# The last tile of a gated cross-attention kernel in two halves of 256 columns, with its sum on VectorE and its norm weight applied ahead of the root

### What does this kernel compute?

```python
memory_proj = jnp.einsum('bme,de->bmd', memory, W_mem)          # 16 x 375 x 512
scores = jnp.einsum('bnd,bmd->bnm', hidden_states, memory_proj) / jnp.sqrt(jnp.float32(D))
attn = jax.nn.softmax(scores, axis=-1)
memory_context = jnp.einsum('bnm,bmd->bnd', attn, memory_proj)
gate_input = jnp.concatenate([hidden_states, memory_context], axis=-1)
gate = jax.nn.sigmoid(jnp.einsum('bnf,df->bnd', gate_input, W_gate) + b_gate)
fused = hidden_states + gate * memory_context
var = jnp.mean(jnp.square(fused), axis=-1, keepdims=True)
out = fused * jax.lax.rsqrt(var + EPS) * norm_w
```

### What does the change do?

The context of tile 13 is made in two halves of 256 columns, each in a PSUM bank of its own, and bias, tanh, gate, sum and square follow by halves. The sum with x moves from GpSimd to VectorE. The square leaves two partial sums, which GpSimd adds in two small instructions. The norm weight is multiplied in ahead of the root's arrival, into the other `gated` buffer, and then the left half is multiplied by the root on VectorE and stored through the SP queue, the right half on ScalarE and stored through ScalarE's queue. The other 13 tiles are unchanged.

```diff
@@ -25,6 +25,8 @@
 SCORE_SCALE = float(D) ** -0.5
 EPS = 1e-6
 WARM_UP = 8
+LAST = T - 1
+HALF = D // 2
 
 QUERIES_OF = {2: 1, 6: 2, 8: 3}
 SPARE_LOGIT = {1: 0, 2: 0, 3: 1}
@@ -89,6 +91,8 @@
         aT_hi = sb("aT_hi", [P, KE, RING], F32R)
         aT_lo = sb("aT_lo", [P, KE, RING], F32R)
         sq_sum = sb("sq_sum", [P, T])
+        sq_half = sb("sq_half", [P, 2])
+        mean_left = sb("mean_left", [P, 1])
         mean = sb("mean", [P, T])
         rstd = sb("rstd", [P, T])
 
@@ -139,6 +143,15 @@
 
         def ring(b):
             return slice(N * b % RING, N * b % RING + N)
+
+        logit_half_ok, tanh_half, ctx_half, gated_half, fused_half, scaled_half, sq_half_made, sum_made = (
+            sem(n) for n in ("logit_half_ok", "tanh_half", "ctx_half", "gated_half", "fused_half", "scaled_half",
+                             "sq_half_made", "sum_made"))
+        left_made, right_made, stored_left, stored_right = (
+            sem(n) for n in ("left_made", "right_made", "stored_left", "stored_right"))
+        halves = (slice(0, HALF), slice(HALF, D))
+        last_ctx = (p_ctx[LAST % 2], p_ctx[1 - LAST % 2])
+        last_scaled = gated[:, 1 - LAST % 2]
 
         block = ctx.enter_context(nc.Block())
 
@@ -208,9 +221,11 @@
                     store(before)
                     if before + XN < T:
                         load_rows(before + XN)
-            store(T - 1)
+            sp.wait_ge(left_made, 1)
+            sp.dma_start(out[LAST, :, halves[0]], x_nat[:, LAST % XN, halves[0]]).then_inc(stored_left, 16)
             for s in range(XN):
-                sp.wait_ge(stored[s], 16 * len(range(s, T, XN)))
+                sp.wait_ge(stored[s], 16 * len(range(s, LAST, XN)))
+            sp.wait_ge(stored_left, 16)
 
         @block.tensor
         def _(pe):
@@ -342,6 +357,15 @@
                     mm = three(p_ctx[t % 2][:, :], aT_hi[:, e, cols], aT_lo[:, e, cols], wc_hi[:, e], wc_lo[:, e],
                                e == 0, e == KE - 1)
                 mm.then_inc(ctx_made, 1)
+
+            def last_context():
+                cols = slice(P * LAST % RING, P * LAST % RING + P)
+                pe.wait_ge(gated_made, LAST)
+                for h, half in enumerate(halves):
+                    for e in range(KE):
+                        mm = three(last_ctx[h][:, half], aT_hi[:, e, cols], aT_lo[:, e, cols],
+                                   wc_hi[:, e, half], wc_lo[:, e, half], e == 0, e == KE - 1)
+                    mm.then_inc(ctx_half, 1)
 
             pe.wait_ge(warm_ok, 1)
             for _ in range(WARM_UP):
@@ -375,7 +399,10 @@
                     queries(QUERIES_OF[b], 1)
                 if t is not None:
                     logits_from_a(t)
-                    context(t)
+                    if t < LAST:
+                        context(t)
+                    else:
+                        last_context()
 
         @block.scalar
         def _(act):
@@ -431,6 +458,16 @@
                 act.wait_ge(fused, t + 1)
                 nc.scalar.activation(gated[:, t % 2], x_nat[:, t % XN], ACT.Square,
                                      accum_out=sq_sum[:, t:t + 1]).then_inc(sq_made, 1)
+
+            def last_tanh(h):
+                act.wait_ge(logit_half_ok, h + 1)
+                nc.scalar.activation(gated[:, LAST % 2, halves[h]], gated[:, LAST % 2, halves[h]], ACT.Tanh, scale=0.5)\
+                    .then_inc(tanh_half, 1)
+
+            def last_square(h):
+                act.wait_ge(fused_half, h + 1)
+                nc.scalar.activation(gated[:, LAST % 2, halves[h]], x_nat[:, LAST % XN, halves[h]], ACT.Square,
+                                     accum_out=sq_half[:, h:h + 1]).then_inc(sq_half_made, 1)
 
             for k in (0, 1):
                 act.dma_start(x_raw[:, 0, k], xT[0, :, k]).then_inc(ld_x0[k], 16)
@@ -482,9 +519,20 @@
                     high_q(QUERIES_OF[b], 1, p_logit[SPARE_LOGIT[QUERIES_OF[b]]])
                 for g, half in HIGH_X_AT.get(b, ()):
                     high_x(g, half)
-                if t is not None:
+                if t == LAST:
+                    last_tanh(0)
+                    last_tanh(1)
+                elif t is not None:
                     tanh(t)
-            square(T - 1)
+            last_square(0)
+            last_square(1)
+            act.wait_ge(scaled_half, 2)
+            act.wait_ge(rstd_made, T)
+            nc.scalar.activation(x_nat[:, LAST % XN, halves[1]], last_scaled[:, halves[1]], ACT.Copy,
+                                 scale=rstd[:, LAST:T]).then_inc(right_made, 1)
+            act.wait_ge(right_made, 1)
+            act.dma_start(out[LAST, :, halves[1]], x_nat[:, LAST % XN, halves[1]]).then_inc(stored_right, 16)
+            act.wait_ge(stored_right, 16)
 
         @block.vector
         def _(dve):
@@ -552,6 +600,32 @@
                 dve.wait_ge(rstd_made, t + 1)
                 nc.vector.scalar_tensor_tensor(out=x_nat[:, t % XN], in0=x_nat[:, t % XN], scalar=rstd[:, t:t + 1],
                                                in1=bw[:, 1], op0=ALU.mult, op1=ALU.mult).then_inc(out_made, 1)
+
+            def last_bias(h):
+                if h == 0:
+                    dve.wait_ge(logit_made, T)
+                    dve.wait_ge(sq_made, LAST - 1)
+                nc.vector.tensor_tensor(gated[:, LAST % 2, halves[h]], p_logit[LAST % 2][:, halves[h]],
+                                        bw[:, 0, halves[h]], ALU.add).then_inc(logit_half_ok, 1)
+
+            def last_gate(h):
+                dve.wait_ge(tanh_half, h + 1)
+                dve.wait_ge(ctx_half, h + 1)
+                nc.vector.scalar_tensor_tensor(out=gated[:, LAST % 2, halves[h]], in0=gated[:, LAST % 2, halves[h]],
+                                               scalar=1.0, in1=last_ctx[h][:, halves[h]], op0=ALU.add,
+                                               op1=ALU.mult).then_inc(gated_half, 1)
+
+            def last_fuse(h):
+                dve.wait_ge(ld_xn[LAST % XN], 16 * (LAST // XN + 1))
+                dve.wait_ge(gated_half, h + 1)
+                nc.vector.tensor_tensor(x_nat[:, LAST % XN, halves[h]], x_nat[:, LAST % XN, halves[h]],
+                                        gated[:, LAST % 2, halves[h]], ALU.add).then_inc(fused_half, 1)
+
+            def last_scale(h):
+                dve.wait_ge(fused_half, h + 1)
+                dve.wait_ge(sq_made, LAST)
+                nc.vector.tensor_tensor(last_scaled[:, halves[h]], x_nat[:, LAST % XN, halves[h]],
+                                        bw[:, 1, halves[h]], ALU.mult).then_inc(scaled_half, 1)
 
             nc.vector.memset(warm[:, :], 1.0 / D).then_inc(warm_ok, 1)
             nc.vector.memset(probs[:, :, M:], 0.0).then_inc(padded, 1)
@@ -610,10 +684,20 @@
                     low_q(QUERIES_OF[b], 1, p_logit[SPARE_LOGIT[QUERIES_OF[b]]])
                 if before is not None:
                     output(before)
-                if t is not None:
+                if t == LAST:
+                    last_bias(0)
+                    last_bias(1)
+                elif t is not None:
                     add_bias(t)
-            gate_context(T - 1)
-            output(T - 1)
+            for h in (0, 1):
+                last_gate(h)
+                last_fuse(h)
+            last_scale(0)
+            last_scale(1)
+            dve.wait_ge(scaled_half, 1)
+            dve.wait_ge(rstd_made, T)
+            nc.vector.tensor_scalar(x_nat[:, LAST % XN, halves[0]], last_scaled[:, halves[0]], rstd[:, LAST:T], None,
+                                    ALU.mult).then_inc(left_made, 1)
 
         @block.gpsimd
         def _(pool):
@@ -650,8 +734,15 @@
                     root(before)
                 for g, k in LOW_X_AT.get(b, ()):
                     low_x(g, k)
-            fuse(T - 1)
-            root(T - 1)
+            pool.wait_ge(sq_half_made, 1)
+            nc.gpsimd.tensor_scalar(mean_left[:, :], sq_half[:, 0:1], 1.0 / D, EPS, ALU.mult, ALU.add)\
+                .then_inc(sum_made, 1)
+            pool.wait_ge(sum_made, 1)
+            pool.wait_ge(sq_half_made, 2)
+            nc.gpsimd.tensor_scalar(mean[:, LAST:T], sq_half[:, 1:2], 1.0 / D, mean_left[:, 0:1], ALU.mult, ALU.add)\
+                .then_inc(mean_made, 1)
+            pool.wait_ge(mean_made, T)
+            nc.gpsimd.tensor_tensor(rstd[:, LAST:T], mean[:, LAST:T], neg_half[:, :], ALU.pow).then_inc(rstd_made, 1)
 
 
 _INS = ["x", "ctx_1024", "L0_xattn_W_mem", "L0_xattn_W_gate", "L0_xattn_b_gate", "L0_xattn_norm_w"]
```

### Where does the old version spend its time?

One profiled execution on the slowest core, in us unless ns is written; L12 is line 12 of the kernel. 1 busy time (PEld: TensorE's weight loads), 2 busy tenths in 40 slices (PEclk: granted clock), 3 DMA queues, 4 the chain that ended last, 5 costly groups with the idle time before them and its releaser, 6 DMA issues.

```text
span 160.8 us, 2270 instructions
## 1 busy us (share of the span) xinstructions
PE 151.9 (95%) x808; PEld 131.8 (82%) x808; DVE 92.2 (57%) x168; ACT 66.2 (41%) x139; POOL 47.9 (30%) x61
## 2 busy tenths in 40 slices
PE   7999999999999999999999999999999999999910
PEld 7888988898888888899897997898988887888800
DVE  0878899761775756154466638365565655624411
ACT  3767777352362515361561523251515152322130
POOL 1000005940662753074057500050404031313140
PEclk9999999999999999999999999999999999999995
DMA  5999999910272639461163521851817121010101
GB/s 153 372 399 411 414 402 394 412 68 0 71 260 95 230 82 372 168 217 42 50 205 136 181 80 65 253 200 65 256 72 259 65 67 52 19 47 18 65 0 65
DMA packets 11098, 27.27 MB, mean 170 GB/s; under 512 B 1232, under 2 KB 2256, under 8 KB 11088
## 3 DMA queue, kind: packets, MB, share of 16 engines
q1 hardware_dynamic: 10800, 26.68, 45.9%
q10 hardware_dynamic: 288, 0.46, 0.8%
HBM read 23.46 MB, written 3.67 MB: 169 GB/s over the span
## 4 chain that ended last, share of the span: by engine, by line
PE 95%; DVE 1%; POOL 1%; issue 0%; ACT 0%; POOLq 0%; ACTq 0%; DVEq 0%
PE p_logit L218 14%; PE p_logit L220 14%; PE p_logit L219 14%; PE p_aT L307 13%; PE p_ctx L219 4%; PE p_ctx L218 4%; PE p_ctx L220 4%; PE p_scores L283 4%; PE p_scores L285 3%; PE p_scores L290 3%; PE p_probsT L297 3%; PE p_scores L348 2%; PE p_q L218 2%; PE p_q L219 2%; PE p_q L220 2%; PE p_ctx L265 1%
## 5 line engine op out<-in xcount | busy, mean ns | idle before, releaser
L636 POOL TENSOR_TENSOR wg<-wg 128x512 f32<-128x512 f32 x14 | 18.0, 1288 | 59.6 <-DVE wg L547 59.4
L630 POOL TENSOR_TENSOR x_lo<-x_raw,x_hi 128x448 fp32r<-128x448 f32 x12 | 18.9, 1591 | 36.0 <-ACT x_hi L383 36.0
L307 PEld LDWEIGHTS p_aT<-wq,mem_n 128*128 128x128 f32 x192 | 23.8, 191 | 1.2 <-issue 0.2
L218 PE MATMUL p_logit<-wg_hi,x_hi 128*128 128x512 f32 x56 | 24.4, 435 | 0.2 <-issue 0.2
L307 PE MATMUL p_aT<-wq,mem_n 128*128 128x112 f32 x192 | 23.8, 274 | 0.0
L428 ACT ACTIVATE wg<-wg 128x512 f32<-128x512 f32 x14 | 8.8, 631 | 35.6 <-DVE wg L542 35.6
L220 PE MATMUL p_logit<-wg_lo,x_hi 128*128 128x512 f32 x56 | 22.1, 395 | 0.0
L219 PE MATMUL p_logit<-wg_hi,x_lo 128*128 128x512 f32 x56 | 21.8, 390 | 0.0
L493 DVE TENSOR_TENSOR mem_t_lo<-mem_t,mem_t_hi 128x752 fp32r<-128x752 f32 x16 | 15.0, 940 | 10.5 <-ACT mem_t_hi L383 10.4
L401 ACT ACTIVATE probs<-p_scores,neg_max 112x375 f32<-112x375 f32 x16 | 9.2, 575 | 23.2 <-DVE neg_max L519 23.2
L547 DVE SCALAR_TENSOR_TENSOR wg<-wg,p_ctx 128x512 f32<-128x512 f32 x14 | 9.6, 689 | 12.7 <-PE p_ctx L220 7.3
(11 more groups left out here) (87 smaller groups left out, 284.8 us busy)
## 6 DMA issues: line engine op xcount, KB each, us to landing
mem_n<-memN SPq DMA_DIRECT2D x16, 384.0 KB, 6.3
mem_t<-memT SPq DMA_DIRECT2D x16, 376.0 KB, 4.0
wg<-xN SPq DMA_DIRECT2D x14, 256.0 KB, 2.7
out<-wg SPq DMA_DIRECT2D x14, 256.0 KB, 2.0
x_raw<-xT SPq DMA_DIRECT2D x3, 896.0 KB, 12.3
wg<-w_gateT SPq DMA_DIRECT2D x4, 512.0 KB, 7.4
wq<-w_mem SPq DMA_DIRECT2D x4, 128.0 KB, 3.9
wc<-w_memT SPq DMA_DIRECT2D x1, 512.0 KB, 10.6
```

The lines of the kernel that those rows point to most:

```text
L218: pe.matmul(out, w_hi, m_hi, start=first, stop=False)
L307: mm = pe.matmul(p_aT[:, e * N:(e + 1) * N], mem_n[:, b % GROUP, t * E + e * P:t * E + (e + 1) * P], probsT[:, b % 2, t * N:(t + 1) * N], ...
L630: nc.gpsimd.tensor_tensor(x_lo[:, k, cols], x_raw[:, g % 2, k], f32(x_hi[:, k, cols]), ALU.subtract).then_inc(xs_lo_ok, 1)
L636: nc.gpsimd.tensor_tensor(x_nat[:, t % XN], x_nat[:, t % XN], gated[:, t % 2], ALU.add).then_inc(fused, 1)
```

### How long did it take before?

| what | value |
|---|---|
| median of 3 executions | 161.52 us (161.47 to 161.88) |
| profiled execution, its own time | 162.57 us |
| span of the profiled execution | 160.8 us |
| TensorE busy | 151.9 us (95% of the span) |
| VectorE, ScalarE, GpSimd busy | 92.2, 66.2, 47.9 us |
| TensorE's share of the chain that ended last | 95% |
| the six context matmuls of the last tile, 512 columns | starts 0.23 us apart, from 151.70 us; the last is over at 153.28 in the chain of waits |
| bias of the last tile on VectorE | 151.91 to 152.60 us |
| store of a tile, 256 KB, issue to landing | 2.0 us, median of 14 |

### What happened to the run time?

New time over old: 0.9925, so faster.

| | before | after |
|---|---|---|
| median of 8 executions, same chip | 161.55 us (161.35 to 161.89) | 160.67 us (160.08 to 160.93) |
| ratio to before, 95% interval | | 0.9925 [0.9907, 0.9943] |
| the same two kernels timed again later (15 and 10 executions) | 161.93 us | 160.73 us, ratio 0.9935 [0.9915, 0.9954] |
| span of the profiled execution | 160.8 us | 158.3 us |
| VectorE, ScalarE, GpSimd busy | 92.2, 66.2, 47.9 us | 93.3, 67.1, 47.0 us |

The account below looks back on a forecast made before the run. TensorE was taken to bound the kernel up to the last context's end, then a serial chain of waits. Gains of 0.82, 0.2 and 0.33 us, together 1.35, less 0.1 for stores, net 1.25: 160.25 us, between 159.9 and 160.9.

Parts of the forecast that it names:

- 0.82 us for this: Last tile, up to the sum with x: halves on VectorE would end at 154.65 instead of 155.47 us, gaining 0.82 us.
- The second term: Last tile's square on ScalarE: the second half square would take 0.42 instead of 0.63 us, gaining 0.2 us.
- twelve context passes of 256 columns: Last context on TensorE: twelve passes for six take about as long, so the second half is ready for its gate.
- the root would take as long as before: Last tile, between square and output: the root's time was forecast unchanged, with no gain or loss.
- The output term: Last tile's output behind the root: halves on two engines would take 0.42 instead of 0.75 us, gaining 0.33 us.
- the term of the wrong sign: Last tile's stores: 0.1 us lost for 1 KB rows and the handover to ScalarE's queue.
- The rival of the forecast: Half stores land late, 3.9 us as in the opening against 2.0: loss of 0.55 us, 162.1 us; chance of slower 0.03.
- the two wrong terms: Behind the square, the root forecast to stay as long; at the end, the stores forecast to lose 0.1 us.

### Why was the prediction right?

It forecast 160.25 us with a range of 159.9 to 160.9 us; the kernel took 160.67 us where the one before took 161.55 us, 0.88 us less, and 1.20 us less when both were timed again (ratios 0.9925 and 0.9935). The forecast gain was 1.25 us. The tail, from the end of the last logit pass to the end of the span, was 8.92 us before and shrank by 1.41 and 1.48 us in two traces.

The main cause of the gain is that behind the last matmul only one engine worked at a time, and the change shortens that serial chain in three places: up to the sum with x, at the square, and at the output with its store. The largest part, 0.85 us, comes from taking the sum with x off GpSimd and from halving: the sum ended 2.76 instead of 3.61 us after the last logit pass. The forecast had 0.82 us for this, from 0.42 us for each 256-column instruction on VectorE against 1.26 us for the sum on GpSimd; 0.85 us was measured. With the sum moved alone, the tail fell by 0.59 us; with the early steps at full width and everything else as changed, the root came 0.29 us later. The two aren't independent: with the halves kept and the sum put back on GpSimd the tail was only 0.08 to 0.15 us longer, since GpSimd's left half (0.7 us) then ran beside VectorE's right gate.

The second term, 0.2 us for a half square at the end instead of a whole one, was measured as 0.21 us. I had given twelve context passes of 256 columns the time of the old six, by twelve passes of 112 columns that took 1.49 us. They fit: they start 0.12 us apart, the last one 1.30 us after the first, and the left gate waited for the tanh, not for TensorE.

That the root would take as long as before was wrong by 0.16 us. Two partial sums need a second small GpSimd instruction with an operand from the first, 0.27 us instead of 0.19 us, which starts 0.17 instead of 0.08 us after the square.

The output term, 0.33 us for halves on two engines, was right for VectorE's half (0.44 instead of 0.77 us behind the root), and wrong for ScalarE's: it started 0.37 us late and took 0.51 us where I had 0.42 us. It ended 0.88 us behind the root. That cost little: with the start mended by exchanging ScalarE's two waits, the half ended 0.35 us earlier in the tail, and the tail was only 0.08 us shorter than in the changed kernel's first trace and 0.01 us shorter than in its second. SP, which waits for the left half's store, ends the kernel then. The 0.51 us are 510 ns against 417 ns for 256 columns with constants, 93 ns more. The Trainium skill (ScalarE: Activation LUTs, What ACT_TABLE_LOAD costs) gives about 93 ns more for each [128,1] pointer operand, which the root is here. The traces agree.

The stores were the term of the wrong sign. I took 0.1 us off for rows of 1 KB and two queues; in fact the left half's store, issued 0.44 us earlier than the right one, took 1.81 us from output to landing against 2.09 us for 256 KB, and the right one 1.84 us. The rival of the forecast, landings of 3.9 us as in the opening, didn't come. The Trainium skill has, for DMAs of the GpSimd path, a large fixed part and a small one by bytes (DMA: Bandwidth & Descriptors, Anatomy of one DMA — SWDGE (gpsimd) path). These stores go by SP's and ScalarE's queues, which that section doesn't price, but they are alike in kind, as half the bytes saved 0.28 of 2.09 us. The right half also found time behind its landing: ScalarE was through its last instruction 0.19 us later, where SP takes 0.57 to 0.61 us, which paid for the late start. With one output and one store put back, the tail grew by 0.49 us, so output and stores together are worth more than the 0.23 us that the forecast gave them. No run separates the norm weight's early multiplication, the two output halves and the two stores from each other.

So the two wrong terms partly cancel: a loss of 0.16 us at the root that wasn't forecast, and at the stores a gain of 0.18 us (0.28 us up to the landing, 0.10 us lost behind it, by the left half) instead of a loss of 0.1 us. That leaves 1.25 us forecast against 1.41 us in the tail, and part of the closeness is luck.

The forecast time is 0.42 us low although the tail gained more than forecast, so the rest lies ahead of the tail. If each execution's span is its time less 1.8 us, as in the profiled ones, and its tail is that of the traces, the last logit pass ended near 150.85 us in the median execution before and near 151.4 us in the median one after. That is an estimate, since only one execution of each timing has a trace. The opening is a likely reason: in the eight traces the last logit pass ended anywhere between 150.61 and 151.87 us, and two traces of the changed kernel with tails of 7.51 and 7.44 us differ by 0.85 us there. It isn't shown for the timed executions. Of the changed kernel's first eight, three took 160.1 us, four 160.8 to 160.9 us and one 160.6 us.

By time alone the parts can't be told apart: the sum moved alone gave a ratio of 0.9934 [0.991, 0.9959], all but the early halves 0.9933, all but the halved output and stores 0.994, the whole 0.9925 and 0.9935. Their sizes above rest on the tails of one trace each, two for the changed kernel.

### What carries over to other kernels?

Behind the last matmul count every instruction: moving one 1.26 us step from GpSimd to an engine that does it in 0.69 us was worth 0.59 us of 161.5 us. Halves of 256 columns cost 61% of the whole each on VectorE (0.42 of 0.69 us), so they pay only where two engines overlap, and moving a step and halving it can be two ways to the same gain, not to be added. When two engines end a kernel, follow each to its own end, past the landing of its store, before mending either, and compare two traces from a common point near the change, since an opening can differ by 1 us with no change to it.

### What did the runs show of the hardware that was not expected?

The lower clock of the opening lasts differently long. Passes of 0.37 us (half rate) gave way to 0.20 us at 7.35 us in the kernel before and between 4.90 and 7.17 us in seven other traces, two of them of the same kernel (5.27 and 7.17 us); TensorE had been busy with hardly a gap since 1.03 us in all of them. The row of the granted clock in the profile's page reads full in these slices, but only for want of a record: the trace's first record of the clock, at the full level, begins at 7.19 us in the kernel before and between 3.95 and 6.88 us in the others (4.71 and 6.88 us in the two of the same kernel), and the passes quicken behind it. The last logit pass ended later nearly in the order of these records, from 150.61 us for 3.95 us to 151.87 us for 7.19 us. The Trainium skill has this in TensorE: Matmul & The Clock Gate, What's actually happening: the first matmuls run at half rate, and how many do varies from run to run. The traces agree.

An activation can start 0.36 to 0.37 us after the event that released it, in all three traces of the same ScalarE code, and 0.03 us after it with its two waits exchanged. With the same two waits in the old order but other instructions before them it was 0.08 us. What sets this stays open.

The way from the last landing to the end of the span was 0.78 to 0.79 us in the three traces with one store on SP's queue, 0.41 us in three with a store on each of two queues, and 0.49 and 0.77 us in the other two of these. The engines' last instructions account for it. SP was through 0.57 to 0.61 us after its store's landing in all eight traces, ScalarE 0.19 to 0.20 us after its own in four of five, and the end came 0.21 to 0.22 us after the later of the two. The 0.49 us are the kernel with ScalarE's waits exchanged, where SP was last; the 0.77 us are the one with the early steps at full width, where ScalarE took 0.55 us. Why it did, and why SP takes longer than ScalarE, stays open.
